# Moving the multiplication of the second attention's probabilities from DVE to GpSimd

## The chip, the cores and the metric

The kernel runs on all 8 cores of one Trainium2 chip. Each core takes 4 of the 32 batches and its own copy of all weights; no data goes between cores. A core has TensorE (PE, the matrix engine), DVE (VectorE), ScalarE (ACT), GpSimd (POOL) and SyncE (SP), which here only issues DMAs. The metric is the device time in microseconds of the slowest core.

## The reference

For each batch `x` is 128 rows of 256 values. Four blocks are added to it in turn, each with a tanh gate. The change lies in the third, a cross attention with 16 heads of 64 values:

```python
x = x + tanh(g_xattn[0]) * L0_xattn(layernorm(x), ctx, ctx)      # 8 heads of 32
x = x + tanh(g_ffn[0]) * L0_ffn(layernorm(x), ...)
x = x + tanh(g_xattn[1]) * L1_xattn(layernorm(x), ctx, ...)      # 16 heads of 64
x = x + tanh(g_ffn[1]) * L1_ffn(layernorm(x), ...)               # 32 experts, 8 chosen, 2 shared

def L1_xattn(x, context, ...):
    q = layernorm(x) @ w_q;  k, v = split(context @ w_kv)
    attn = softmax(q * SCALE @ k)        # 128x128 for each of 16 heads
    out = (attn @ v) @ w_out + b_out
    return out * tanh(gate)
```

The softmax is exp(score - maximum), divided by its row sum; the division is done as a multiplication with the inverse of the sum.

## The kernel before, in words

Everything is written out by hand: each engine has a block with its instructions in a fixed order, and semaphores tie them together. No scheduler changes that order. The kernel has three parts: the first attention with the dense block and the projections (to about 75 us), the second attention (to about 126 us), and the router with 34 experts (to the end). The projections, the output projection and the experts use products in three passes, for which each operand is split into a high part (ScalarE) and a low part (GpSimd or DVE, a subtraction).

The second attention (class Attention1) runs over 8 steps u, one for half of the heads of one batch: 8 heads of 128x128. The tile `probs` has two places, for even and odd u. In a step:

- TensorE computes the scores into two PSUM banks (`scores`, line 638). DVE takes the negative maxima of 8 heads (`maxima`, line 689, two instructions).
- ScalarE takes the exponentials in 8 instructions of 128x128 with the row sums on the side (`exponentials`, line 729). They wait until TensorE has transposed the probabilities of step u-2 from the same place.
- DVE takes the inverse of the 8 sums (line 697) and multiplies the whole place, 128x1024, in one instruction (line 699); the inverse is one value per row and head, repeated over 128 columns. This is `normalised`; it raises `scaled`.
- TensorE waits for `scaled` and transposes the 8 blocks into banks 4 and 5 (`transposed_probs`, line 646). DVE copies bank 4 (line 705), ScalarE bank 5 (line 736).
- TensorE multiplies with the values into bank 6 (`values`, line 665), ScalarE copies out the high part (`high_output`, line 744), and DVE the low part (`low_output`, line 710).
- TensorE projects with the output weights (`projected`, 12 matmuls of lines 62 to 64 for a share), in shares that lie behind steps 2, 4, 5, 6 and 7.

TensorE's order in step u is: transposes of u, scores of u+3, shares of the projection, values of u. DVE's is: copy of bank 4 for u, `normalised` of u+1, maxima of u+3, then at some steps the residual and the statistics of a batch, and `low_output` of u. ScalarE's is: copy of bank 5 for u, exponentials of u+2, `high_output` of u, and at steps 3 and 5 the high part of the first two experts' weights (line 988).

In these steps GpSimd has only small work: the inverse deviation for three batches (lines 163 and 166), the low part of the router's input (`router.low`, line 817) at steps 3, 6 and 7, and the low part of the weights of the first two experts (`weights_low`, line 1008, "the splits" below) at the end of steps 3 and 5, each as soon as ScalarE has the high part. The split of the first two experts and the router's low parts of the first two batches are what the first expert's products wait for at step 7.

Of the kernel before, what the change touches and what calls it, by code (L numbers as in the profile page):

```python
# [14 lines left out]
ALU = mybir.AluOpType  # L15
# [5 lines left out]
P = 128  # L21
# [325 lines left out]
class Attention0:  # L347
# [79 lines left out]
    def inverse_sums(self, dve, b):  # L427
        s = self.sem
        dve.wait_ge(s["exp_done"], b * 2 + 2)
        dve.reciprocal(self.rinv[:, b, :], self.rsum[:, b, :]).then_inc(s["inverse_done"], 1)  # L430
# [175 lines left out]
class Attention1:  # L606
# [84 lines left out]
                                    X, ALU.max, negate=True)  # L691
        ins.then_inc(s["max_ready"], 1)

    def normalised(self, dve, u):
        s, par = self.sem, u % 2
        dve.wait_ge(s["exp_done"], 2 * (u + 1))
        dve.reciprocal(self.rinv[:, par, :], self.rsum[:, par, :]).then_inc(s["inverse_done"], 1)
        dve.wait_ge(s["inverse_done"], u + 1)
        dve.tensor_tensor(self.pr[:, par], self.pr[:, par], self.rinv[:, par, :].unsqueeze(2).broadcast_to([P, 8, P]),  # L699
                          ALU.mult).then_inc(s["scaled"], 1)  # L700

    def copy_probs0(self, dve, u):
        s = self.sem
# [377 lines left out]
def build(nc, a):  # L1081
    with ExitStack() as ctx:
# [12 lines left out]
        a1 = Attention1(k, w, proj, ffn, router, sem, sb)  # L1095
# [27 lines left out]
        @block.sync  # L1123
        def _(sp):
            k.load_x_and_constants(sp)
            for p in range(NP):
                k.load_context(sp, p)
            w.load(sp, w.KEY)
            k.load_more_constants(sp)
            for c in (w.VALUE, w.QUERY, w.OUT):  # L1130
                w.load(sp, c)
            for e in range(NE):
                ex.load(sp, e)
            ex.store(sp)

        @block.gpsimd
        def _(pool):
            k.set_constants(pool)
            def low(chunk, quarters):
                for q in quarters:  # L1140
                    w.low(pool, chunk, q)


            for b in range(NB):
                norm0.inverse_deviation(pool, b)
            w.context_low(pool, 0)
            a0.mask_keys_pool(pool, 2)
            low(w.KEY, range(4))
            a0.mask_keys_pool(pool, 3)
            low(w.VALUE, range(4))  # L1150
            norm1.inverse_deviation(pool, 0)
            norm1.inverse_deviation(pool, 1)
            low(w.QUERY, range(0, 2))
            ffn.hidden_biases(pool)
            k.gate_biases(pool)
            low(w.QUERY, range(2, 3))
            w.context_low(pool, 1)
            low(w.QUERY, range(3, 4))

            ffn.add_bias(pool, 0)  # L1160
            ffn.add_bias(pool, 1)
            norm1.inverse_deviation(pool, 2)
            ffn.add_bias(pool, 2)
            low(w.OUT, range(0, 2))
            norm1.inverse_deviation(pool, 3)
            ffn.add_bias(pool, 3)
            norm2.inverse_deviation(pool, 0)
            low(w.OUT, range(2, 4))
            a1.add_bias(pool, 0)
            a1.add_bias(pool, 1)  # L1170
            norm2.inverse_deviation(pool, 1)
            a1.add_bias(pool, 2)
            a1.add_bias(pool, 3)

            for u in range(a1.STEPS):
                if u in normed_in:
                    router.low(pool, normed_in[u])
                if u in updated_in:
                    norm3.inverse_deviation(pool, updated_in[u])
                if u in first_splits:  # L1180
                    ex.weights_low(pool, first_splits.index(u))
            norm3.inverse_deviation(pool, NB - 1)
            for e in range(len(first_splits), RING):
                ex.weights_low(pool, e)

            for e in range(EARLY):
                ex.hidden_low(pool, e)
                if e >= 2:
                    ex.weights_low(pool, e - 2 + RING)
            for e in range(EARLY - 2 + RING, NE):  # L1190
                ex.weights_low(pool, e)

        @block.vector
        def _(dve):
            def copy_units(units):
                for i in units:
                    if not by_act(i):
                        proj.copy(dve, False, i)
# [97 lines left out]
            a1.maxima(dve, 0)  # L1296
            a1.maxima(dve, 1)
            copy_units(q1[0:2])
            a1.normalised(dve, 0)
            copy_units(q1[2:4])  # L1300
            a1.maxima(dve, 2)
            for u in range(a1.STEPS):
                a1.copy_probs0(dve, u)
                if u in normed_in:
                    norm3.apply(dve, normed_in[u])
                if u + 1 < a1.STEPS:
                    a1.normalised(dve, u + 1)
                if u + 3 < a1.STEPS:
                    a1.maxima(dve, u + 3)
                if u in updated_in:  # L1310
                    b = updated_in[u]
                    a1.residual(dve, b)
                    dve.wait_ge(a1.sem["added"], b + 1)
                    norm3.moments(dve, b)
                a1.low_output(dve, u)
# [273 lines left out]
```

## Time and profile before

| | |
|---|---|
| median of the runs shown | 281.82 us (276.55 and 287.08) |
| profiled execution, its own time | 277.02 us |
| its span, core 4, the slowest of 8 | 275.2 us |
| spans of the 8 cores | 270.6 to 275.2 us |
| mean granted TensorE clock of the cores | 0.987 to 0.999 of full speed |
| ScalarE busy over the span | 147.1 us (53%) |
| chain of work that ended last | PE 67%, DVE 18%, ACT 5% |

The page shows one execution on its slowest core. The time of an execution and its span differ by what lies before the first and after the last instruction, here 1.8 us. A busy share over the whole span mixes three parts of the kernel that have different limits, so what the change meets has to be read from the 42 us in which the second attention runs. In a timeline row stand start, duration, engine, source line, operation, output and inputs with their shapes, how many instructions are merged, and in brackets how long the engine was idle just before and what released it. A duration includes the start and the drain of an instruction, so the next one of the same engine can start some 0.08 us before the end that a row gives.

### The profile page before, as it was taken

Reading aid. Unit: us, or ns where it says so; the run is one execution under the profiler, and the core shown is the slowest. Engines: PE = TensorE matmul, PEld = TensorE weight load, DVE = VectorE, ACT = ScalarE, POOL = GpSimd, SP = SyncE. Lnnn points to the kernel's source line nnn. Section 1 sums busy time; section 2 is a strip of 40 time slices with the busy share of each in tenths; the row PEclk is TensorE's granted clock in tenths of the full one; section 3 lists DMA queues with packets and bytes.
Section 4 is the critical chain, followed back from the end, with each engine's and each line's share of the span. In section 5 each row is a group of like instructions: output and inputs, shape, how many; then the busy total and the mean of one; then the engine's idle time right before and its main releaser. Section 6 shows DMA issues by size and latency. Waiting matters only on the chain.

```text
span 275.2 us, 4757 instructions; the slowest of 8 cores (270.6 to 275.2 us)
## 1 busy us (share of the span) xinstructions
PE 249.0 (90%) x1672; PEld 214.2 (78%) x1672; DVE 196.1 (71%) x399; ACT 147.1 (53%) x388; POOL 121.9 (44%) x114
## 2 busy tenths in 40 slices
PE   0799998888799898996999999999999999999994
PEld 0357987777688787896778888888888888888893
DVE  1564648978578989946998676686676776766766
ACT  2788775366369969644245543543544534534420
POOL 2579794514400013528247965435435345345200
PEclk9997999999999999999999999999999999999999
DMA  5965220000050001012301442332322323321002
GB/s 129 290 216 156 67 87 1 2 0 0 2 173 2 2 0 57 15 50 69 102 0 60 118 140 88 114 90 84 114 76 99 114 75 100 114 69 48 0 0 76
DMA packets 7734, 20.64 MB, mean 75 GB/s; under 512 B 800, under 2 KB 2464, under 8 KB 7200
## 3 DMA queue, kind: packets, MB, share of 16 engines
q1 hardware_dynamic: 7712, 20.36, 24.4%
q8 instruction: 13, 0.21, 0.3%
q14 instruction: 9, 0.07, 0.1%
HBM read 19.83 MB, written 0.52 MB: 74 GB/s over the span
## 4 chain that ended last, share of the span: by engine, by line
PE 67%; DVE 18%; ACT 5%; issue 4%; DMA 2%; POOL 1%; DVEq 1%; SPq 0%; ACTq 0%
PE bank L62 19%; PE bank L63 18%; PE bank L64 18%; PE bank L387 3%; DVE a_update L581 3%; DVE probs L699 3%; DMA ctxT<-in_ctxT 2%; DVE x_normed L172 2%; ACT probs L729 2%; PE bank L402 2%; PE bank L646 2%; PE bank L412 1%; DVE x_resident L1042 1%; DVE a_oT_low L710 1%; DVE probsT L705 1%
## 5 line engine op out<-in xcount | busy, mean ns | idle before, releaser
L1008 POOL TENSOR_TENSOR w_low<-w_raw,w_high 128x768 fp32r<-128x768 f32 x34 | 63.1, 1857 | 53.6 <-ACT w_high L988 53.6
L1002 ACT ACTIVATE gu_high<-gu 128x512 fp32r<-128x512 f32 x34 | 21.5, 632 | 74.9 <-PE bank L64 62.1
L1042 DVE SCALAR_TENSOR_TENSOR x_resident<-bank,combine,x_resident 128x256 f32<-128x256 f32 x136 | 56.3, 477 | 0.0
L62 PE MATMUL bank<-hT_high,w_high 128*128 128x512 f32 (+1 forms) x144 | 55.4, 385 | 0.2 <-issue 0.2
L63 PE MATMUL bank<-hT_high,w_low 128*128 128x512 f32 (+1 forms) x144 | 54.8, 381 | 0.0
L64 PE MATMUL bank<-hT_low,w_high 128*128 128x512 f32 (+1 forms) x144 | 54.5, 379 | 0.0
L1018 DVE TENSOR_TENSOR gu<-silu,bank 128x512 f32<-128x512 f32 x34 | 23.4, 688 | 36.7 <-ACT silu L995 35.0
L62 PE MATMUL bank<-w_high,gu_high 128*128 128x256 f32 x136 | 38.5, 283 | 1.0 <-POOL gu_low L1027 0.7
L64 PE MATMUL bank<-w_low,gu_high 128*128 128x256 f32 x136 | 38.2, 281 | 0.0
L63 PE MATMUL bank<-w_high,gu_low 128*128 128x256 f32 x136 | 38.2, 281 | 0.0
L64 PEld LDWEIGHTS bank<-hT_low,w_high 128*128 128x128 f32 x144 | 27.0, 188 | 5.5
L62 PEld LDWEIGHTS bank<-hT_high,w_high 128*128 128x128 f32 x144 | 27.0, 188 | 5.2 <-DVE gu L1018 0.7
L63 PEld LDWEIGHTS bank<-hT_high,w_low 128*128 128x128 f32 x144 | 27.1, 188 | 3.9
L988 ACT ACTIVATE w_high<-w_raw 128x768 fp32r<-128x768 f32 x34 | 28.2, 836 | 0.0
L62 PEld LDWEIGHTS bank<-w_high,gu_high 128*128 128x128 f32 x136 | 25.5, 188 | 3.3 <-POOL gu_low L1027 1.6
L63 PEld LDWEIGHTS bank<-w_high,gu_low 128*128 128x128 f32 x136 | 25.5, 188 | 1.2
L64 PEld LDWEIGHTS bank<-w_low,gu_high 128*128 128x128 f32 x136 | 26.0, 191 | 0.0
L216 POOL TENSOR_TENSOR attn_w_low<-attn_w_raw,attn_w_high 128x512 fp32r<-128x512 f32 x16 | 20.6, 1310 | 11.8 <-ACT attn_w_high L211 11.6
L729 ACT ACTIVATE probs<-bank,a_minus_max 128x128 f32<-128x128 f32 x64 | 22.7, 404 | 2.0 <-DVE a_minus_max L689 2.0
L163 POOL TENSOR_TENSOR n_veps<-n_mv,eps 128x1 f32<-128x1 f32 x12 | 2.7, 226 | 46.0 <-DVE n_mv L154 46.0
L995 ACT ACTIVATE silu<-bank 128x512 f32<-128x512 f32 x34 | 20.2, 594 | 1.4 <-PE bank L64 1.4
L1027 DVE TENSOR_TENSOR gu_low<-gu,gu_high 128x512 fp32r<-128x512 f32 x26 | 17.7, 680 | 0.0
(148 smaller groups left out, 507.9 us busy)
## 6 DMA issues: line engine op xcount, KB each, us to landing
w_raw<-in_experts SPq DMA_DIRECT2D x34, 384.0 KB, 3.1
attn_w_raw<-in_attn_w SPq DMA_DIRECT2D x4, 1024.0 KB, 8.7
constants_b<-in_pack_b SPq DMA_DIRECT2D x1, 607.0 KB, 12.4
x_resident<-in_x SPq DMA_DIRECT2D x2, 256.0 KB, 4.2
ctxT<-in_ctxT SPq DMA_DIRECT2D x2, 256.0 KB, 6.5
ctx<-in_ctx SPq DMA_DIRECT2D x2, 256.0 KB, 7.7
out_x<-x_resident SPq DMA_DIRECT2D x4, 128.0 KB, 1.8
constants_a<-in_pack_a SPq DMA_DIRECT2D x1, 68.5 KB, 3.3
```

Of the source, the lines that this page charges most:

```text
L62: pe.matmul(out, ah, bh, start=first, stop=False)
L63: pe.matmul(out, al, bh, start=False, stop=False)
L64: return pe.matmul(out, ah, bl, start=False, stop=last)
L216: pool.tensor_tensor(self.l[c][:, at], self.raw[:, c % 2, at], self.h[c][:, at].bitcast(F32), ALU.subtract)\
L729: ins = act.activation(self.pr[:, par, hh, :], self.k.bank[2 * par + e][:, m * P:m * P + P], ACT.Exp, bias=self.nmax[:, par, m, e:e + 1], ...
L988: act.activation(self.wh[:, r, :], self.raw[:, e % RAW, :], ACT.Copy).then_inc(self.high_done, 1)
L995: act.activation(self.silu[:, e % 2], self.BG[e % 2][:], ACT.Silu).then_inc(s["silu_done"], 1)
L1002: act.activation(self.gh[:, e % 2], self.gu[:, e % 2], ACT.Copy).then_inc(s["hi_done"], 1)
L1008: pool.tensor_tensor(self.wl[:, r, :], self.raw[:, e % RAW, :], self.wh[:, r, :].bitcast(F32), ALU.subtract)\
L1018: dve.tensor_tensor(self.gu[:, e % 2], self.silu[:, e % 2], self.BU[e % 2][:], ALU.mult)\
L1027: eng.tensor_tensor(self.gl[:, e % 2], self.gu[:, e % 2], self.gh[:, e % 2].bitcast(F32), ALU.subtract)\
L1042: dve.scalar_tensor_tensor(xb, self.BY[e % 2][b // 2][:, b % 2 * D:b % 2 * D + D], self.router.comb[:, b, e:e + 1], xb, ALU.mult, ALU.add)\
```

## The change

`normalised` is divided in two. DVE keeps the reciprocal (`inverse_sums`), in the place where the pair stood. GpSimd gets the multiplication, with the same operands and shape. For the semaphores: GpSimd waits for `inverse_done`, and DVE, from step 2 on, waits for the multiplication of two steps earlier before it overwrites the inverse sums.

```diff
-    def normalised(self, dve, u):
+    def inverse_sums(self, dve, u):
         s, par = self.sem, u % 2
         dve.wait_ge(s["exp_done"], 2 * (u + 1))
+        if u >= 2:
+            dve.wait_ge(s["scaled"], u - 1)
         dve.reciprocal(self.rinv[:, par, :], self.rsum[:, par, :]).then_inc(s["inverse_done"], 1)
-        dve.wait_ge(s["inverse_done"], u + 1)
-        dve.tensor_tensor(self.pr[:, par], self.pr[:, par], self.rinv[:, par, :].unsqueeze(2).broadcast_to([P, 8, P]),
-                          ALU.mult).then_inc(s["scaled"], 1)
+
+    def normalised(self, pool, u):
+        s, par = self.sem, u % 2
+        pool.wait_ge(s["inverse_done"], u + 1)
+        pool.tensor_tensor(self.pr[:, par], self.pr[:, par], self.rinv[:, par, :].unsqueeze(2).broadcast_to([P, 8, P]),
+                           ALU.mult).then_inc(s["scaled"], 1)
...
+            a1.normalised(pool, 0)
             for u in range(a1.STEPS):
+                if u + 1 < a1.STEPS:
+                    a1.normalised(pool, u + 1)
                 if u in normed_in:
                     router.low(pool, normed_in[u])
...
                 if u + 1 < a1.STEPS:
-                    a1.normalised(dve, u + 1)
+                    a1.inverse_sums(dve, u + 1)
```

In GpSimd's queue the multiplications stand ahead of the other work of a step. Before, this is its order from step 2 to step 6 (lines as in the kernel before; `w_low` is a split):

```order
L163 TENSOR_TENSOR n3_veps<-n3_mv,eps 128x1
L166 TENSOR_TENSOR n3_rstd<-n3_veps,minus_half 128x1
L817 TENSOR_TENSOR hT_low<-hT,hT_high 128x2x128
L1008 TENSOR_TENSOR w_low<-w_raw,w_high 128x768
L163 TENSOR_TENSOR n3_veps<-n3_mv,eps 128x1
L166 TENSOR_TENSOR n3_rstd<-n3_veps,minus_half 128x1
L1008 TENSOR_TENSOR w_low<-w_raw,w_high 128x768
L817 TENSOR_TENSOR hT_low<-hT,hT_high 128x2x128
```

After, in the numbering of the changed kernel, it is this; the first row stands for the multiplications of steps 0 to 3, the next ones are those of steps 4, 5 and 6, and 7:

```order
L704 TENSOR_TENSOR probs<-probs,a1_inverse_sum 128x1024 x4
L163 TENSOR_TENSOR n3_veps<-n3_mv,eps 128x1
L166 TENSOR_TENSOR n3_rstd<-n3_veps,minus_half 128x1
L704 TENSOR_TENSOR probs<-probs,a1_inverse_sum 128x1024
L822 TENSOR_TENSOR hT_low<-hT,hT_high 128x2x128
L1013 TENSOR_TENSOR w_low<-w_raw,w_high 128x768
L704 TENSOR_TENSOR probs<-probs,a1_inverse_sum 128x1024 x2
L163 TENSOR_TENSOR n3_veps<-n3_mv,eps 128x1
L166 TENSOR_TENSOR n3_rstd<-n3_veps,minus_half 128x1
L1013 TENSOR_TENSOR w_low<-w_raw,w_high 128x768
L704 TENSOR_TENSOR probs<-probs,a1_inverse_sum 128x1024
L822 TENSOR_TENSOR hT_low<-hT,hT_high 128x2x128
```

The multiplication of step 5 stands right behind the first split, and that of step 7 right behind the second.

On DVE the same stretch of steps 1 and 2 before (the place of `probs` is multiplied between the reciprocal and the maxima):

```order
L705 COPY probsT<-bank4 128x512
L697 RECIPROCAL a1_inverse_sum<-a1_row_sum 128x8
L699 TENSOR_TENSOR probs<-probs,a1_inverse_sum 128x1024
L689 TENSOR_REDUCE a1_minus_max<-bank0 128x4
L689 TENSOR_REDUCE a1_minus_max<-bank1 128x4
L710 TENSOR_TENSOR a1_oT_low<-bank6,a1_oT_high 128x512
```

and after:

```order
L710 COPY probsT<-bank4 128x512
L699 RECIPROCAL a1_inverse_sum<-a1_row_sum 128x8
L689 TENSOR_REDUCE a1_minus_max<-bank0 128x4
L689 TENSOR_REDUCE a1_minus_max<-bank1 128x4
L715 TENSOR_TENSOR a1_oT_low<-bank6,a1_oT_high 128x512
```

Nothing else of DVE's order moved, and the orders of TensorE, ScalarE and SyncE are the same.

## Rows read from the trace of the kernel before

**Rows 1.** The page's head and first part: busy time, share, instructions.
```profile
span 275.2 us, 4757 instructions; the slowest of 8 cores (270.6 to 275.2 us)
PE 249.0 (90%) x1672; PEld 214.2 (78%) x1672; DVE 196.1 (71%) x399; ACT 147.1 (53%) x388; POOL 121.9 (44%) x114
```

**Rows 2.** Second attention: us; busy of PE, PEld, DVE, ACT, POOL; clock; DMA; GB/s.
```profile
84.00:126.00 42.00, 39.04 (x408) 34.57 (x406) 35.39 (x59) 32.01 (x129) 9.64 (x14) 1.00 0.07 20
```

**Rows 3.** What TensorE waited for, 84 to 126 us: total, times, longest.
```profile
PE bank L646 <- DVE probs L699: 1.8, 5, 0.8
PE bank L665 <- DVE probsT L705: 0.7, 1, 0.7
```

**Rows 4.** Timeline of TensorE: transposes of probabilities T(1) to T(7), scores, values.
```profile
87.41 1.09 PE L646 MATMUL bank<-constants_a,probs 128*128 128x128 f32 x8
88.55 1.16 PE L638 MATMUL bank<-kT,qT 64*128 64x128 f32 x16
...
90.41 1.09 PE L665 MATMUL bank<-probsT,v 128*64 128x128 f32 x16 [0.69 <-DVE probsT L705]
91.73 1.09 PE L646 MATMUL bank<-constants_a,probs 128*128 128x128 f32 x8 [0.23 <-DVE probs L699]
...
97.92 1.09 PE L646 MATMUL bank<-constants_a,probs 128*128 128x128 f32 x8
...
101.70 1.09 PE L646 MATMUL bank<-constants_a,probs 128*128 128x128 f32 x8 [0.18 <-DVE probs L699]
...
107.27 1.09 PE L646 MATMUL bank<-constants_a,probs 128*128 128x128 f32 x8 [0.75 <-DVE probs L699]
...
111.03 1.09 PE L646 MATMUL bank<-constants_a,probs 128*128 128x128 f32 x8 [0.22 <-DVE probs L699]
...
116.63 1.09 PE L646 MATMUL bank<-constants_a,probs 128*128 128x128 f32 x8 [0.41 <-DVE probs L699]
```

**Rows 5.** Timeline of DVE: reciprocals and multiplications.
```profile
90.22 0.19 DVE L697 RECIPROCAL a_inverse_sum<-a_row_sum 128x8 f32<-128x8 f32 x1
90.45 1.22 DVE L699 TENSOR_TENSOR probs<-probs,a_inverse_sum 128x1024 f32<-128x1024 f32 x1
...
94.22 1.23 DVE L699 TENSOR_TENSOR probs<-probs,a_inverse_sum 128x1024 f32<-128x1024 f32 x1
...
98.02 0.18 DVE L154 BATCH_NORM_AGGREGATE n_mv<-n_stats 128x2 f32<-128x6 f32 x1
...
100.19 0.20 DVE L697 RECIPROCAL a_inverse_sum<-a_row_sum 128x8 f32<-128x8 f32 x1
...
104.38 2.83 DVE L699 TENSOR_TENSOR probs<-probs,a_inverse_sum 128x1024 f32<-128x1024 f32 x1
...
113.73 2.84 DVE L699 TENSOR_TENSOR probs<-probs,a_inverse_sum 128x1024 f32<-128x1024 f32 x1
```

**Rows 6.** Timeline of GpSimd: one inverse deviation, the two splits.
```profile
98.28 0.19 POOL L163 TENSOR_TENSOR n_veps<-n_mv,eps 128x1 f32<-128x1 f32 x1 [25.16 <-DVE n_mv L154]
...
104.30 1.83 POOL L1008 TENSOR_TENSOR w_low<-w_raw,w_high 128x768 fp32r<-128x768 f32 x1
...
113.66 1.83 POOL L1008 TENSOR_TENSOR w_low<-w_raw,w_high 128x768 fp32r<-128x768 f32 x1 [0.66 <-ACT w_high L988]
```

**Rows 7.** GpSimd's instructions by form: busy us, mean ns, idle before.
```profile
L486 POOL TENSOR_TENSOR qT<-ctxT,constants_a 128x512 f32<-128x512 f32 x4 | 4.3, 1086 | 0.0
...
L750 POOL TENSOR_TENSOR x_plus_bias<-x_resident,gated_bias 128x256 f32<-128x256 f32 x4 | 2.9, 737 | 0.0
...
L124 POOL TENSOR_TENSOR gated_bias<-constants_b,gates_tanh 128x256 f32<-128x256 f32 x1 | 0.6, 613 | 0.0
...
L123 POOL TENSOR_TENSOR gates_tanh<-gates_tanh 128x1 f32<-128x1 f32 x1 | 0.2, 190 | 0.0
```

**Rows 8.** Timeline, an early stretch: GpSimd beside DVE work on PSUM.
```profile
16.88 2.50 POOL L216 TENSOR_TENSOR attn_w_low<-attn_w_raw,attn_w_high 128x512 fp32r<-128x512 f32 x2 [1.67 <-ACT attn_w_high L211]
...
17.80 0.68 DVE L424 TENSOR_REDUCE a_minus_max<-bank 128x4 f32<-128x512 f32 x1
```

More of the change, by code:

```diff
@@ L1298, in _ @@
             copy_units(q1[0:2])
-            a1.normalised(dve, 0)
+            a1.inverse_sums(dve, 0)
             copy_units(q1[2:4])
```

## The prediction

> **What bounds the kernel now.** I read the page's first part and then went to the stretch in which the changed code runs. Over the whole span TensorE is busy 90%, DVE 71% and GpSimd 44% [rows 1]. The eight steps of the second attention, from the first transposes of probabilities to the last normalisation, lie between 84 and 126 us. In those 42 us TensorE is busy 39.04 us and DVE 35.39 us, while GpSimd works 9.64 us [rows 2]; the granted clock is 1.00 throughout. So GpSimd has room, and TensorE is nearly the bound. The waits of TensorE in this stretch say what it lacks: 1.8 us in five waits for the multiplication on DVE (line 699), and 0.7 us in one wait for a PSUM copy [rows 3]. The reader is to see two things here. First, no relief of DVE can give back more than about 2.5 us, under 1% of the time. Second, the multiplication is already what TensorE waits for at five of eight steps, so a slower one is felt at once, where no other work of TensorE covers it.
>
> I call T(u) the eight transposes of step u (line 646), which wait for the multiplication of step u, M(u). T(1), T(2), T(3), T(4), T(5), T(6) and T(7) start at 87.41, 91.73, 97.92, 101.70, 107.27, 111.03 and 116.63 [rows 4].
>
> **What is removed.** Eight multiplications leave DVE, six of 1.22 to 1.23 us and two of 2.83 and 2.84 us [rows 5]. The two long ones start at 104.38 and 113.73. Beside them stand GpSimd's weight splits, from 104.30 and 113.66, of 1.83 us each [rows 6]. The first split ends at 106.13, and the long multiplication at 107.21, 1.08 us later; so DVE got nothing done while GpSimd ran. The Trainium skill, page "SBUF — State Buffer", section "SBUF: two separate sides", says that the pair of SBUF ports that DVE and GpSimd share is an exclusive lock held for a whole instruction, for DVE instructions with two SBUF inputs among others; by this rule the trace agrees. The change takes this collision away. It does not take away the wait, because both instructions then stand in one queue: the order shows M(5) right behind the first split and M(7) right behind the second.
>
> **What is added: one GpSimd instruction of 128x1024 per step.** The trace has no such row. The nearest are the ones whose second operand is also one value repeated: 0.613 us for 128x256 (line 124) and 1.086 us for 128x512 (line 486, two of whose four were next to DVE work). A GpSimd instruction on one element takes 0.190 us [rows 7]. Per element that is (0.613 - 0.190)/256 = 1.65 ns and (1.086 - 0.190)/512 = 1.75 ns. For 1024 elements: 0.19 + 1024 x 1.65 to 1.75 ns = 1.88 to 1.98 us; I take 1.93. The upper bound is from a row with two full operands: 0.737 us for 128x256 (line 750), (0.737 - 0.190)/256 = 2.14 ns, so 2.38 us. The lower bound is DVE's own 1.22 us. The multiplication has one full and one repeated operand, as lines 124 and 486 have nearly, which is why I stay near the low rows.
>
> The handoff: DVE's statistics at 98.02 last 0.18 us [rows 5] and GpSimd starts on them at 98.28 [rows 6], 0.08 us after their end. From a multiplication to TensorE it takes 91.73 - (90.45 + 1.22) = 0.06 us, and I take the same from GpSimd. So before, T followed the reciprocal's start by 0.23 + 1.22 + 0.06 = 1.51 us (90.22 to 91.73). After, it is 0.19 + 0.08 + 1.93 + 0.06 = 2.26 us, which is 0.75 us more at each step that nothing covers.
>
> **Step by step on TensorE.** M(0) ended before T(0) was due, and it is covered. T(1) moves from 87.41 to 88.16. Then come 1.09 us of transposes and 1.16 us of scores, the latter at 88.55 before, so the values could start at 90.41. That is when they started before, after a gap of 0.69 us for a PSUM copy that does not hang on M(1) [rows 4]. This gap covers M(1), only just.
>
> T(2): its reciprocal (90.22) is behind that same copy and doesn't move. T(2) goes from 91.73 to 92.48, +0.75. Behind it TensorE has scores, two shares of the projection and the values without a gap, so T(3) moves by 0.75 with it. M(3) was done at 94.22 + 1.23 = 95.45, 2.5 us before T(3); it is covered.
>
> T(4) waited 0.18 us for M(4). Its reciprocal, at 100.19, follows the values of step 2 through ScalarE and DVE and is now at 100.94; T(4) is at 100.94 + 2.26 = 103.20, +1.50.
>
> T(5): the first split hangs on ScalarE work behind T(3), which is 0.75 late, so it runs from 105.05 to 106.88. M(5) stands behind it, although its reciprocal is ready by then. T(5) is at 106.88 + 1.93 + 0.06 = 108.87, +1.60.
>
> T(6): DVE no longer loses 1.6 us at M(5), so this reciprocal comes about 1.2 us after T(5), at 110.07, and M(6) is ready for TensorE at 112.33. TensorE comes free at 111.03 - 0.22 + 1.60 = 112.41. It is covered, and the old gap closes.
>
> T(7): the second split waits for ScalarE, which waits for the values of step 5, which are 1.60 late. It runs from 115.26 to 117.09, and M(7) behind it. T(7) is at 117.09 + 1.93 + 0.06 = 119.08, +2.45.
>
> Behind T(7) TensorE has work without a gap until the last normalisation, so the 2.45 us pass to the end. Written with m for the instruction's duration, T(2) adds m - 1.18, and T(5) and T(7) add m - 1.08 each: the sum is 3m - 3.34 us, 2.45 at 1.93 and 3.80 at 2.38. The expert stage is not touched. The profiled execution took 277.02 us with a span of 275.2; 277.02 + 2.45 = 279.5 us. The median shown, 281.82, is that of 276.55 and 287.08; the profiled time lies by the lower one, and I forecast on that footing.
>
> **Costed at nothing.** The reciprocals stay. The new wait of DVE for "scaled" of two steps earlier is met long before, since T of that step needed it. The maxima come some 1.2 us earlier on DVE; ScalarE is not waiting for them here, so they give nothing. What DVE does beside M(u) is mostly on PSUM: with GpSimd busy from 16.88 for 2.50 us, DVE's reduction of a PSUM bank at 17.80 took its usual 0.68 us [rows 8]. Were that cover gone, each step would put up to 1.9 us of DVE behind GpSimd. The splits and the low parts of the router's input in GpSimd's queue move behind multiplications; the first expert's product needs the low part that follows M(7), and that instruction has the size of line 750's, 0.74 us [rows 7], and fits under the 1.09 us of T(7).
>
> **Rivals.** Rival 1. The instruction costs as much as one with two full operands. Then m is 2.38 and the time 277.02 + 3.80 = 280.8 us. Against it stand the two rows with a repeated operand [rows 7]. The Trainium skill, page "GPSIMD Engine Reference", section 3.1, measures 4497 ns for a tensor_tensor of 2048 elements per partition, about 2.6 cycles each, a limit of reading two operands; by half of this, an estimate of 2.3 us, the result would be 280.6 us. 14%.
>
> Rival 2. Nothing covers: T(1), T(3) and T(6) pay too, for instance because ScalarE follows each late T in a cycle that I drew too loosely. Five steps pay 0.75 and T(5) and T(7) pay m - 1.08 = 0.85: 3.75 + 1.70 = 5.45, so 282.5 us. 10%.
>
> Rival 3. Slower by over 2%: GpSimd's instruction itself is far longer than its rows let expect. By 3m - 3.34 the bound of 5.54 us is passed at m = 2.96 us; at 3.2 us it is 283.3. No row of GpSimd comes near this per element [rows 7]. 6%.
>
> Rival 4. Faster: DVE's relief counts and GpSimd's length does not. All five waits for the multiplication and the one for the copy vanish: 277.02 - 2.5 = 274.5 us at best. It needs m below 1.1 us, or multiplications started that much earlier, which the reciprocals' places forbid. 8%, with most of it between 275 and 277.
>
> **How the numbers follow.** My forecast has 62%, and its own range is 278.5 to 280.2. The range from 276.5 to 283.0 leaves out half of rivals 3 and 4 each, and adds 0.5 us above rival 2 for the spread between executions (276.55 and 277.02). A difference of 2%, 5.5 us, is about what a measurement of this kernel can tell from none. Faster by over that needs more than all the waits there are: 2%. Slower: rival 3 and almost half of rival 2, 10%. The rest, 88%, is no change.
>
> **What would show it.** In the changed kernel the GpSimd instruction takes 1.9 to 2.0 us where it runs alone. T(4) waits about 0.9 us for GpSimd, T(5) about 0.8, T(7) about 1.5, T(6) nothing; M(5) and M(7) start at the end of a split, not at a reciprocal. TensorE's idle time between 84 and 128 us grows by about 2.4 us, and the expert stage is as long as before. It is wrong if m is above 2.2 us, if T(1), T(3) or T(6) waits, or if DVE rows on PSUM stretch beside GpSimd.

## The result, and the profile after

The changed kernel takes 1.0115 times as long as the kernel before, with a 95% interval of 1.0089 to 1.0141: by 277 us that is 3.2 us more, 2.5 to 3.9. The medians are 280.82 us (11 runs) and 277.35 us (10 runs); both include executions in which two or more cores ran at a lower clock throughout, and this ratio and all ratios and medians below leave those out. The profiled execution took 280.25 us, 3.23 more than the 277.02 of before. The forecast was 279.5 us, 2.5 more on the footing of the profiled execution, and no change beyond 2%. It lay below the 281.82 us that was shown as the median of before, while the kernel got slower; this median was of two executions, and the larger number of runs puts it at 277.35.

The page of the slowest core, core 0, with its head, first part, granted clock by fortieths of the span, and the group of the moved multiplication (busy us, mean ns, idle before):

```profile
span 278.4 us, 4763 instructions; the slowest of 8 cores (274.6 to 278.4 us)
...
PE 251.0 (90%) x1672; PEld 217.5 (78%) x1672; DVE 184.2 (66%) x391; ACT 147.3 (53%) x388; POOL 136.3 (49%) x122
...
PEclk9997999999999999998699999999999999999999
...
L704 POOL TENSOR_TENSOR probs<-probs,a_inverse_sum 128x1024 f32<-128x1024 f32 x8 | 15.2, 1897 | 18.8 <-DVE a_inverse_sum L699 18.8
```

DVE's share falls from 71% to 66% and GpSimd's rises from 44% to 49% [rows 1]. The GpSimd instruction takes 1.897 us. The clock line has an 8 and a 6 at the start of the expert stage.

What TensorE waited for from 84 to 129 us, in total, times and longest:

```profile
PE bank L646 <- POOL probs L704: 4.8, 5, 1.4
```

Before it was 1.8 us in five waits, and 0.7 for a PSUM copy [rows 3]. So TensorE's waits grew by 2.3 us. Its timeline, T(0) to T(7), with the gap for M(u) in brackets:

```profile
84.00 1.09 PE L646 MATMUL bank<-constants_a,probs 128*128 128x128 f32 x8
...
88.14 1.09 PE L646 MATMUL bank<-constants_a,probs 128*128 128x128 f32 x8 [0.79 <-POOL probs L704]
...
90.43 1.09 PE L665 MATMUL bank<-probsT,v 128*64 128x128 f32 x16
92.46 1.10 PE L646 MATMUL bank<-constants_a,probs 128*128 128x128 f32 x8 [0.94 <-POOL probs L704]
...
98.64 1.09 PE L646 MATMUL bank<-constants_a,probs 128*128 128x128 f32 x8
...
103.14 1.09 PE L646 MATMUL bank<-constants_a,probs 128*128 128x128 f32 x8 [0.90 <-POOL probs L704]
...
108.77 1.09 PE L646 MATMUL bank<-constants_a,probs 128*128 128x128 f32 x8 [0.80 <-POOL probs L704]
...
112.30 1.09 PE L646 MATMUL bank<-constants_a,probs 128*128 128x128 f32 x8
...
118.90 1.09 PE L646 MATMUL bank<-constants_a,probs 128*128 128x128 f32 x8 [1.41 <-POOL probs L704]
```

Beside [rows 4], each T stands within 0.2 us of where the prediction put it. T(7) follows T(0) by 34.90 us on this core and by 34.89 to 34.97 on all eight; before it was 32.65. The values of step 1 stand at 90.43, for 90.41 before: their gap has only moved ahead of T(1). GpSimd's timeline shows both multiplications that stand behind a split:

```profile
105.02 1.84 POOL L1013 TENSOR_TENSOR w_low<-w_raw,w_high 128x768 fp32r<-128x768 f32 x1
106.81 1.90 POOL L704 TENSOR_TENSOR probs<-probs,a_inverse_sum 128x1024 f32<-128x1024 f32 x1
...
115.16 1.83 POOL L1013 TENSOR_TENSOR w_low<-w_raw,w_high 128x768 fp32r<-128x768 f32 x1 [1.35 <-ACT w_high L993]
116.95 1.89 POOL L704 TENSOR_TENSOR probs<-probs,a_inverse_sum 128x1024 f32<-128x1024 f32 x1
```

The last router transposes, which wait for the last normalisation, stand at 129.81 us on core 0, where the kernel before had them at 127.53 on its core 4 (the two T(0) are at 84.00 and 83.98). That is 2.28 us. The row of before:

```profile
127.53 0.44 PE L775 MATMUL bank<-constants_a,x_normed 128*128 128x128 f32 x2 [1.80 <-DVE x_normed L172]
```

The spans differ by 278.4 - 275.2 = 3.2 us. So 0.9 us came behind this point, where the change touches nothing. The stretches from 126 us (us; busy of PE, PEld, DVE, ACT, POOL with instructions; granted clock; DMA share; GB/s) show what is different there. Before, core 4:

```profile
126.00:131.00 5.00, 2.92 (x22) 2.73 (x23) 3.43 (x3) 2.25 (x5) 5.00 (x3) 1.00 0.40 99
131.00:136.00 5.00, 4.63 (x27) 3.48 (x25) 4.76 (x14) 1.69 (x3) 1.40 (x2) 1.00 0.42 137
136.00:141.00 5.00, 4.63 (x25) 3.52 (x25) 4.68 (x22) 1.12 (x2) 1.29 (x1) 1.00 0.00 0
```

After, core 0:

```profile
126.00:131.00 5.00, 2.82 (x23) 2.51 (x23) 2.72 (x4) 1.82 (x4) 3.90 (x4) 0.97 0.08 8
131.00:136.00 5.00, 5.00 (x23) 5.00 (x24) 4.11 (x9) 2.16 (x3) 2.37 (x2) 0.50 0.75 216
136.00:141.00 5.00, 5.00 (x27) 4.46 (x26) 4.72 (x14) 1.11 (x2) 1.28 (x1) 0.84 0.03 12
```

The granted clock is 0.50, the lower of TensorE's two levels (1.2 and not 2.4 GHz), from 131 us for almost 7 us. What TensorE did before it fell was to stand idle for 1.8 us:

```profile
127.73 0.28 PE L64 MATMUL bank<-hT_low,w_high 128*128 128x256 f32 x1
129.81 0.44 PE L780 MATMUL bank<-constants_a,x_normed 128*128 128x128 f32 x2 [1.80 <-DVE x_normed L172]
```

The kernel before has the same wait of 1.80 us there on core 4, and the clock did not fall behind it. TensorE waits there for the last normalisation on DVE (line 172), and this instruction is itself far longer than others of its kind. On core 0 after, first one with no GpSimd work beside it, then the last one, beside three splits of GpSimd:

```profile
100.59 0.40 DVE L172 TENSOR_SCALAR x_normed<-x_resident,n_mv,n_rstd 128x256 f32<-128x256 f32 x1
...
127.81 5.57 POOL L1013 TENSOR_TENSOR w_low<-w_raw,w_high 128x768 fp32r<-128x768 f32 x3
127.87 1.88 DVE L172 TENSOR_SCALAR x_normed<-x_resident,n_mv,n_rstd 128x256 f32<-128x256 f32 x1 [0.93 <-POOL n_rstd L166]
```

Both kernels have this, so it does not explain their difference, but by these rows most of the 1.8 us, 1.88 - 0.40 = 1.5 us as an estimate, looks like one more collision with a split. No run here moved these splits, so this is not shown.

The DVE product of the seventh expert shows what the lower clock costs. On core 4 before it starts at 153.96, 26.4 us behind the last router transposes; on core 0 after it starts at 157.06, 27.25 us behind them. First before, then after:

```profile
153.96 0.69 DVE L1018 TENSOR_TENSOR gu<-silu,bank 128x512 f32<-128x512 f32 x1 [0.34 <-ACT silu L995]
...
157.06 0.69 DVE L1023 TENSOR_TENSOR gu<-silu,bank 128x512 f32<-128x512 f32 x1 [1.17 <-ACT silu L1000]
```

The 3.2 us are thus 2.3 in the second attention and 0.8 to 0.9 at the start of the experts. The experiments ask about both.

### The profile page after: what moved, and what is told of

The parts are those of the page before. It is cut to its first block, busy times and chain, and to the rows that moved or that the text cites. A ratio compares the mean times of both kernels' runs of the same rounds, so it can differ in the third digit from the quotient of the medians.

```text
span 278.4 us, 4763 instructions; the slowest of 8 cores (274.6 to 278.4 us)
## 1 busy us (share of the span) xinstructions
PE 251.0 (90%) x1672; PEld 217.5 (78%) x1672; DVE 184.2 (66%) x391; ACT 147.3 (53%) x388; POOL 136.3 (49%) x122
## 4 chain that ended last, share of the span: by engine, by line
PE 72%; DVE 10%; ACT 6%; POOL 4%; issue 4%; DMA 2%; DVEq 1%; SPq 0%; ACTq 0%; POOLq 0%
PE bank L62 20%; PE bank L63 20%; PE bank L64 20%; PE bank L387 3%; DVE a_update L581 3%; ACT probs L734 3%; DVE x_normed L172 2%; DMA ctxT<-in_ctxT 2%; POOL probs L704 2%; PE bank L646 2%; PE bank L402 1%; POOL w_low L1013 1%; PE bank L412 1%; DVE x_resident L1047 1%; PE bank L665 1%
## 5 line engine op out<-in xcount | busy, mean ns | idle before, releaser
L62 PE MATMUL bank<-hT_high,w_high 128*128 128x512 f32 (+1 forms) x144 | 56.5, 392 | 0.0
L63 PE MATMUL bank<-hT_high,w_low 128*128 128x512 f32 (+1 forms) x144 | 56.0, 389 | 0.0
L64 PE MATMUL bank<-hT_low,w_high 128*128 128x512 f32 (+1 forms) x144 | 55.6, 386 | 0.0
L64 PEld LDWEIGHTS bank<-hT_low,w_high 128*128 128x128 f32 x144 | 28.2, 196 | 5.6
L62 PEld LDWEIGHTS bank<-hT_high,w_high 128*128 128x128 f32 x144 | 28.3, 197 | 4.2
L63 PEld LDWEIGHTS bank<-hT_high,w_low 128*128 128x128 f32 x144 | 28.4, 197 | 3.9
L704 POOL TENSOR_TENSOR probs<-probs,a_inverse_sum 128x1024 f32<-128x1024 f32 x8 | 15.2, 1897 | 18.8 <-DVE a_inverse_sum L699 18.8
```

The lines of the kernel that those rows point to most:

```text
L62: pe.matmul(out, ah, bh, start=first, stop=False)
L63: pe.matmul(out, al, bh, start=False, stop=False)
L64: return pe.matmul(out, ah, bl, start=False, stop=last)
L704: pool.tensor_tensor(self.pr[:, par], self.pr[:, par], self.rinv[:, par, :].unsqueeze(2).broadcast_to([P, 8, P]), ALU.mult).then_inc(s["sc ...
```

## The experiments

In all of them T(0) to T(7) is read on all eight cores, as is the time from the last router transposes to the seventh expert's product, called E below (the seventh of 34 such products, counted from the first; where an expectation says eighth, this one is meant). Cores whose clock is at 0.50 for about 6 us or more behind the last wait are called "long"; there E is 26.8 to 27.3 us. On all others, also those whose clock falls for some 3.4 us only, E is 26.4 or 26.5.

**1. The kernel before once more.** No edit.

> The kernel before, unchanged, for a second profile of all eight cores. Theory A (the time after the second attention got longer because TensorE's clock is granted lower right behind it, and this comes with the waits that the change adds): few of the eight cores show a granted clock well under 1.00 between 126 and 141 us, as in the first profile (three of eight), and from T(0) to T(7) it takes 32.65 us on each core. Rival B (the lower clock is chance that has nothing to do with the kernel): the number of such cores is as often seven of eight as three.

T(7) follows T(0) by 32.62 to 32.70 us on the eight cores. Three cores show a lower clock behind the last router transposes, as in the first profile, here each for 3.4 us, and none is long. So 6 of 16 cores of the kernel before have a lower clock there and 1 of them is long; in the changed kernel it is 7 of 8 and 4. This is the number that theory A names, though two profiles of eight cores can't rule out rival B. The kernel took 275.89 us in this one execution, which gives no ratio.

**2. TensorE kept busy in the waits for GpSimd.**

```diff
+                for _ in range({1: 5, 2: 6, 4: 6, 5: 5, 7: 9}.get(u, 0)):
+                    pe.matmul(k.bank[4][:, 0:P], k.ca("ident"), proj.kT[:, 1, 0, 0:P], start=True, stop=True)
                 a1.transposed_probs(pe, u)
```

> The changed kernel with 5 to 9 extra matmuls of 128x128 on TensorE ahead of its transposes in steps 1, 2, 4, 5 and 7, where TensorE stands idle for GpSimd; their output is overwritten and used by nothing. They take about 0.13 us each and fit into the waits, so T(7) stays 34.9 us behind T(0) by every theory. Theory A (the waits bring the lower clock, which costs up to 0.8 us between the router and the eighth expert): the clock stays at 1.00 between 126 and 141 us on most cores, the eighth expert's product on DVE is 26.4 and not 27.2 us behind the last router transposes, and the time falls by about 0.8 us, to 279.5. Rival B (chance, or the one 1.8 us wait at the last normalisation alone): as many cores as in the changed kernel show a lower clock, and the time is that of the changed kernel, 280.2.

A filling matmul took 0.23 us and not 0.13, so they did not fit: T(7) came 36.5 us behind T(0), 1.6 more than in the changed kernel. Yet the ratio is 1.0116 (1.0087 to 1.0145), that of the changed kernel. Four of eight cores keep 1.00, four have the short stretch, none is long; E is 26.4 or 26.5 on all eight. Against the kernel before, T(7) is 3.9 us later, and the interval, 2.4 to 4.0 us, just reaches that; against the changed kernel the 1.6 us more stand beside 0.8 us less in E. So the time does not contradict the rows, but it can't bear out theory A's 279.5 either. This doesn't settle the clock, since the edit moved the rest as well.

**3. The splits behind the multiplications.**

```diff
                 if u in normed_in:
                     router.low(pool, normed_in[u])
+                if u == 4:
+                    ex.weights_low(pool, 0)
+                if u == 6:
+                    ex.weights_low(pool, 1)
                 if u in updated_in:
                     norm3.inverse_deviation(pool, updated_in[u])
-                if u in first_splits:
-                    ex.weights_low(pool, first_splits.index(u))
```

> The changed kernel with the two weight splits moved in GpSimd's queue behind the multiplication of steps 5 and 7. Theory of the queue (M(5) and M(7) lose their time behind the splits): T(5) starts when TensorE is free, about 108.0 and no longer 108.8; T(7) is 32.5 to 32.8 us behind T(0) and no longer 34.9. That takes back 2.2 us, so 277.0 to 278.0 us, depending on the clock behind it. Rival (what costs is the length of the GpSimd instruction at each step, and the splits only stand in time that is lost anyway): T(7) stays over 34 us behind T(0), and the time is over 279 us.

T(7) follows T(0) by 33.27 to 33.33 us, 1.6 less than in the changed kernel and 0.65 more than in the kernel before. The ratio is 1.0022 (1.0003 to 1.0040). GpSimd's timeline, core 4:

```profile
104.61 1.90 POOL L704 TENSOR_TENSOR probs<-probs,a_inverse_sum 128x1024 f32<-128x1024 f32 x1
106.47 1.81 POOL L1013 TENSOR_TENSOR w_low<-w_raw,w_high 128x768 fp32r<-128x768 f32 x1
109.66 1.90 POOL L704 TENSOR_TENSOR probs<-probs,a_inverse_sum 128x1024 f32<-128x1024 f32 x1 [1.39 <-DVE a_inverse_sum L699]
```

M(5) starts on its reciprocal and T(5) no longer waits. The theory of the queue holds and its rival falls, but I had hoped for 0.5 us more: T(6) now waits 0.73 us, since it is the step whose cover was the lateness of T(5). Of the 2.3 us, 1.6 are the place in the queue. The 0.65 us that are left are a balance: the instruction's length makes T(2) and T(4) 0.7 us later each, and the 0.8 us of the collision are gone (experiment 4). All eight cores have a short stretch of some 3.4 us and none a long one, and E is 26.4 or 26.5 throughout.

**4. The kernel before without the collision.** Multiplication on DVE as before; GpSimd's splits wait for it.

```diff
+                if u == 4:
+                    pool.wait_ge(a1.sem["scaled"], 6)
+                    ex.weights_low(pool, 0)
+                if u == 6:
+                    pool.wait_ge(a1.sem["scaled"], 8)
+                    ex.weights_low(pool, 1)
                 if u in updated_in:
                     norm3.inverse_deviation(pool, updated_in[u])
-                if u in first_splits:
-                    ex.weights_low(pool, first_splits.index(u))
```

> The kernel before, multiplication on DVE, but GpSimd starts the two weight splits only when the multiplication of steps 5 and 7 is done. Theory of the lock (a DVE instruction with two SBUF inputs does nothing while GpSimd runs): all eight multiplications take 1.22 us, the waits of 0.75 and 0.41 us at T(5) and T(7) go, T(7) comes 31.8 us behind T(0) and not 32.65, and the time is 276.2 us where the kernel before has 277.0. Rival (the 2.8 us were not on the path, since ScalarE comes as late): T(7) stays 32.6 us behind T(0) and the time is 277.0.

All eight multiplications take 1.22 to 1.23 us, also those that took 2.83 and 2.84 [rows 5]; core 2:

```profile
103.31 1.23 DVE L699 TENSOR_TENSOR probs<-probs,a_inverse_sum 128x1024 f32<-128x1024 f32 x1
...
112.35 1.23 DVE L699 TENSOR_TENSOR probs<-probs,a_inverse_sum 128x1024 f32<-128x1024 f32 x1
```

T(7) follows T(0) by 31.83 to 31.90 us, 0.8 less, as the theory said. With the splits behind the multiplication in both kernels, the multiplication on GpSimd makes T(7) 33.3 - 31.9 = 1.4 us later. But the ratio is 1.0001 (0.9980 to 1.0022): nothing reached the end. Five of eight cores are long, with E at 26.8 to 27.3; on core 2 the stretch from 131 us and the one before it read:

```profile
126.00:131.00 5.00, 4.62 (x24) 4.51 (x24) 3.31 (x7) 2.82 (x5) 3.23 (x2) 0.55 0.62 167
131.00:136.00 5.00, 5.00 (x24) 4.45 (x23) 4.75 (x13) 1.12 (x2) 1.28 (x1) 0.76 0.20 69
```

This kernel has fewer waits in the second attention than any so far and more long cores. So the theory of experiment 1, that the added waits there bring the lower clock, falls as the whole cause. The new one: the 1.8 us wait at the last normalisation brings it, and how long it stays low differs from kernel to kernel.

**5. The last wait filled, changed kernel.** The same edit is used in experiments 6, 7 and 9 to 12.

```diff
             ex.gate_and_up(pe, 1, 0, 2)
+            for _ in range(7):
+                pe.matmul(k.bank[6][:, 0:P], k.ca("ident"), k.ca("ident"), start=True, stop=True)
             router.transposed(pe, NB - 1)
```

> The changed kernel with 7 extra matmuls (0.23 us each, output used by nothing) in the 1.8 us in which TensorE waits for the last normalisation, ahead of the last router transposes. From T(0) to those transposes it stays 45.8 us by every theory. Theory G (this one wait brings the lower clock that begins within 3 us of it): no core shows a clock under 1.00 between 126 and 141 us, the eighth expert's product is 26.4 to 26.5 us behind the transposes on all cores, and the time falls by 0.5 to 0.9 us to about 279.5. Rival L (it needs idle time all over the stretch, so the waits of the second attention decide): some cores keep the lower clock, and the time stays 280.2.

No core shows a lower clock behind the wait, and E is 26.4 or 26.5 on all. The same stretches on core 0:

```profile
126.00:131.00 5.00, 4.20 (x34) 3.82 (x34) 2.99 (x3) 1.39 (x4) 5.00 (x4) 1.00 0.25 77
131.00:136.00 5.00, 5.00 (x32) 4.27 (x32) 4.76 (x14) 2.54 (x4) 1.51 (x2) 1.00 0.57 159
136.00:141.00 5.00, 4.63 (x25) 3.52 (x24) 4.72 (x17) 1.12 (x2) 1.33 (x2) 1.00 0.00 0
```

The ratio is 1.0079 (1.0051 to 1.0107), where the changed kernel has 1.0115; the median is 278.96 us. T(7) stays 34.9 us behind T(0).

**6. The last wait filled, kernel before.**

> The kernel before with the same 7 matmuls in the same wait. Theory G: no core with a lower clock there; as the kernel before has few long stretches of it (1 core of 16 in two profiles), the time is 276.5, within 0.3 of the kernel before, and the distance to the changed kernel with its wait filled is the 2.3 us of the second attention and no longer 3.2. Rival R (the rest of the 3.2 us is not of the clock): the distance stays 3.2 us.

The ratio is 0.9996 (0.9974 to 1.0018), and the median 276.70 us. One core has a short stretch, none a long one. The distance between experiments 5 and 6 is 278.96 - 276.70 = 2.26 us, which is the 2.25 to 2.3 us by which T(7) moved. This is what theory G expected and not what rival R did: with the clock out of play, the change costs what the second attention shows. The intervals of experiment 5 and of the changed kernel overlap between 1.0089 and 1.0107, so the share of the clock, 0.8 to 0.9 us, rests on E and the stretches of the profiles more than on the ratios.

Each profile is one execution, but the mean granted clock of each core is on record for every execution that a ratio uses. One stretch of 3.4 us at 0.50 takes 1.7/276 = 0.006 off a core's mean. Over all cores the mean is 0.991 in the kernel before (79 executions on four chips), 0.985 in the changed kernel (8) and 0.985 in experiment 4 (12); with the last wait filled it is 0.995 in experiment 5 (10), 0.996 in experiment 6 (12) and 0.997 in experiment 7 (10). So the changed kernel has, on average, about one stretch more on each core than the kernel before, and not by the chance of one profile: its executions have 0.982 to 0.989, those of the kernel before 0.985 to 0.996. The means do not say where in the kernel the stretches lie, but filling the last wait takes nearly all of the difference away. Experiment 2, which fills the earlier waits and not the last, has 0.992 (4): the earlier waits seem to have a part in it too.

**7. The last wait filled, kernel before without the collision.**

> The kernel before with the splits behind the multiplications of steps 5 and 7 (T(7) 31.87 us behind T(0)) and the 7 matmuls in the last wait. Theory G: the 0.8 us won in the second attention, which went to a long stretch at the lower clock on five of eight cores, now reaches the end: 275.8 us, 0.7 to 0.9 less than the kernel before. Rival R: it goes elsewhere, and the time stays 276.7.

No core shows a lower clock, and the ratio is 0.9948 (0.9925 to 0.9971). The 0.8 us that experiment 4 had won and not shown now reach the end, and somewhat more.

**8. Half of the multiplication.** GpSimd multiplies heads 0 to 3 only, so half of that work is left out.

```diff
-        pool.tensor_tensor(self.pr[:, par], self.pr[:, par], self.rinv[:, par, :].unsqueeze(2).broadcast_to([P, 8, P]),
-                           ALU.mult).then_inc(s["scaled"], 1)
+        pool.tensor_tensor(self.pr[:, par, 0:4], self.pr[:, par, 0:4],
+                           self.rinv[:, par, 0:4].unsqueeze(2).broadcast_to([P, 4, P]), ALU.mult).then_inc(s["scaled"], 1)
```

> The changed kernel with GpSimd multiplying only 4 of the 8 heads of a step; the other four stay without their inverse sums, so this leaves out half of that work. By the rows of GpSimd an instruction of 128x512 with a repeated operand takes 1.05 us. If the length of the instruction is what costs: T(2), T(4) come 1.38 us behind the reciprocal (before 1.51), T(5) and T(7) 0.06 + 1.05 us behind a split, so T(7) is 32.3 to 32.7 us behind T(0), and the time is 276.5 to 277.2. If it is the hand-over between engines or GpSimd's place in the queue, whatever the length, T(7) stays over 34 us behind T(0).

The view of line 704, core 6, with shortest, median and longest in ns:

```profile
L704 POOL TENSOR_TENSOR probs<-probs,a_inverse_sum x8: 1038/1040/1043, 80.7 to 114.4; 128x512 f32<-128x512 f32 x8
```

With m = 1.040 the prediction's 3m - 3.34 gives -0.22 us; T(7) follows T(0) by 32.31 to 32.38, 0.3 less than before. The ratio is 0.9991 (0.9967 to 1.0016). It is length that costs, and behind a split every microsecond of it. Three of eight cores are long here, with E at 26.8 to 27.0. The two lengths, 1.040 for 512 elements and 1.897 for 1024, give 1.67 ns an element and 0.18 us besides, which is what the small rows gave [rows 7].

**9. Experiments 3 and 5 together.**

> The changed kernel with the splits behind the multiplications of steps 5 and 7, and the 7 extra matmuls in the last wait. In the earlier run T(7) came 33.3 us behind T(0), 0.64 more than in the kernel before, and the clock cost nothing. So 277.3 us, 0.6 us over the kernel before. Against it: if the queue were not all that was left, it is the same as the changed kernel with the wait filled, 279.0.

T(7) follows T(0) by 33.28 to 33.31 us, E is 26.4 or 26.5, no core is long. The ratio is 1.0016 (0.9994 to 1.0037), or 0.4 us, with 0.65 us expected from T(7) and inside the interval. In its best order the multiplication on GpSimd still does not gain.

**10. The heads shared between both engines.** On top of experiment 9:

```diff
+        dve.wait_ge(s["inverse_done"], u + 1)
+        dve.tensor_tensor(self.pr[:, par, 0:4], self.pr[:, par, 0:4],
+                          self.rinv[:, par, 0:4].unsqueeze(2).broadcast_to([P, 4, P]),
+                          ALU.mult).then_inc(s["scaled0"], 1)
...
-        pool.tensor_tensor(self.pr[:, par], self.pr[:, par], self.rinv[:, par, :].unsqueeze(2).broadcast_to([P, 8, P]),
-                           ALU.mult).then_inc(s["scaled"], 1)
+        pool.tensor_tensor(self.pr[:, par, 4:8], self.pr[:, par, 4:8],
+                           self.rinv[:, par, 4:8].unsqueeze(2).broadcast_to([P, 4, P]), ALU.mult).then_inc(s["scaled"], 1)
...
-        pe.wait_ge(s["scaled"], u + 1)
+        pe.wait_ge(s["scaled0"], u + 1)
         for hh in range(8):
+            if hh == 4:
+                pe.wait_ge(s["scaled"], u + 1)
```

> As the run before, but DVE multiplies heads 0 to 3 and GpSimd heads 4 to 7 of each step, both as soon as the reciprocal is there; TensorE transposes the first four as soon as DVE has done its part. Theory of the lock (two instructions that both read two operands of SBUF on DVE and GpSimd never run side by side): DVE comes first and takes 0.68 us, GpSimd's row takes about 1.6 to 1.7 us, not 1.05, as it works only when DVE is done, and together they take about 1.8 us, more than DVE's 1.22 us for all eight heads. T(7) is 32.3 to 32.9 us behind T(0), the time 276.0 to 276.8, so over the 275.4 of the kernel before with splits behind and the wait filled. Rival (each engine has its own way to SBUF): GpSimd's rows are 1.05 us, the heads are done 1.3 us after the reciprocal, as fast as on DVE alone, T(7) is at 31.9 or less, and the time 275.4 or less.

Only one time of this run can be compared, 276.61 us, so it has no ratio; experiment 11 repeats it. The rows of core 0, DVE and GpSimd for step 2:

```profile
90.00 0.69 DVE L703 TENSOR_TENSOR probs<-probs,a_inverse_sum 128x512 f32<-128x512 f32 x1
...
90.05 1.54 POOL L710 TENSOR_TENSOR probs<-probs,a_inverse_sum 128x512 f32<-128x512 f32 x1 [2.79 <-DVE a_inverse_sum L701]
```

GpSimd's instruction starts 0.05 us after DVE's and takes 1.54 us, where the same size takes 1.04 us alone (experiment 8). It ends at 91.59, 0.90 us after DVE's at 90.69. So the two hardly run side by side, as the theory of the lock says: of its 1.04 us alone, all but 0.14 came after DVE's end. Its 1.54 us lie a little under the 1.6 to 1.7 that the theory gave. The Trainium skill, page "SBUF — State Buffer", section "SBUF: two separate sides", says that whichever of the two starts first has the shared pair of ports for its whole instruction, and by this rule the trace agrees: both directions now stand in rows, DVE held for GpSimd's 1.83 us in [rows 5] and GpSimd held here. The theory was wrong about T(7), which is at 31.71 to 31.75 on the six cores at a clock of 1.00 and not at 32.3 or more. TensorE can start on the four heads of DVE after 0.69 us, and the other four are ready when it comes to them or shortly after: the slowest of these transposes, at T(4), take 1.37 us in place of 1.09.

**11. The same once more, for its time.**

> The kernel with the heads shared between DVE and GpSimd once more, for its time. In its profile T(7) came 31.75 us behind T(0), 0.9 us less than in the kernel before and 0.12 less than with DVE alone and the splits behind; the clock cost nothing. So 275.7 us against 276.7 of the kernel before, a ratio of 0.996 to 0.997, and 0.1 us less than the run beside it. Against it: if work in the expert stage has come later, the ratio is 1.00.

The ratio is 0.9953 (0.9932 to 0.9975), or 1.3 us less than the kernel before. T(7) follows T(0) by 31.68 to 31.75 us, and no core is long.

**12. Experiment 7 once more, beside it.**

> The kernel before with the splits behind and the last wait filled once more, on the same chip as the run beside it: ratio 0.995 as in its first run. If that was chance of the chip, the ratio is 0.998 or more.

The ratio is 0.9981 (0.9957 to 1.0005). The expectation's own bound for "chance of the chip" was 0.998, so the 0.9948 of experiment 7 is not confirmed in its size; the two intervals overlap between 0.9957 and 0.9971. By T(7), at 31.83 to 31.88, it should be 0.8 us, or 0.997, and the mean of the two ratios is 0.9965. Experiment 11 stands below 1 by its interval and experiment 12 does not; their intervals overlap, so which of the two is the faster one stays open. Both are faster than the changed kernel.

## Why the prediction was wrong, and where it was right

Wrong was the step that says "The expert stage is not touched" and, with it, that the 2.45 us "pass to the end" and that "the expert stage is as long as before". The instructions were indeed the same, yet the stage took 0.9 us longer on the slowest core. The granted clock in [rows 2] was read for the stretch of the second attention alone; at its end TensorE stands idle for 1.8 us, and behind this wait the clock falls on some cores for some 3.4 us and on some for almost 7. Only the second costs time, up to 0.8 us: the first six expert products stand at the same distances on all cores, in a stretch where DVE works almost without a gap, and only from the seventh on are the long cores late. Of 16 cores of the kernel before 1 was long, of 8 in the changed kernel 4. Experiments 5 and 6 bear out that this is the rest: with the wait filled, E is 26.4 or 26.5 in the changed kernel, and the two kernels differ by 2.26 us. That the changed kernel has more of these stretches is not chance, as the clocks of all executions show (0.985 for 0.991). Why a kernel whose second attention ends 2.3 us later, or 0.8 us earlier (experiment 4), has more of them than the kernel before was not settled. Experiment 4 speaks against more idle time in the second attention as the whole cause; experiment 2, with less of it, has fewer stretches and no long core although it ends latest of all.

Wrong was also the footing of the forecast, the 277.02 us to which the sum was added, beside the times shown. I put 279.5 us against a median of 281.82, which reads as a faster kernel, and gave 88% to no change. On the profiled execution's footing the direction is right and the size is 2.5 for 3.2 us, 0.9% for 1.15%; but the number that was given lies under the median it stood beside, while the changed kernel took 280.82 where the kernel before took 277.35. The text should have said that it forecasts a slower kernel, about 1%, with the interval of a comparison able to tell this: the intervals here are 0.2 to 0.3% wide to either side and not 2%.

The steps inside the second attention, one by one:
- The instruction's length, 1.93 us from 1.65 to 1.75 ns an element: measured 1.897. Rival 1 (2.38) and rival 3 (2.96) fall. The estimate of 2.3 us, worked out from the 4497 ns of the Trainium skill's page "GPSIMD Engine Reference", section 3.1, was too high for this form: with one operand repeated along the row, 1.9 us was measured, and the measurement decides.
- The collision: right, and shown from both sides in experiments 4 and 10. The change removed it and put both instructions in one queue, and 1.6 of the 2.3 us are that (experiment 3).
- T(1) covered: right in its effect, wrong in its sign in the trace. It waits 0.79 us, though I wrote that a wait there would refute me; this contradicted my own step, which moved T(1) by 0.75 us. The values behind it start at 90.43, for 90.41 before.
- T(2), T(4), T(5) and T(7): 92.46, 103.14, 108.77 and 118.90 for 92.48, 103.20, 108.87 and 119.08. T(7)'s shift is 2.25 us for 2.45; the instruction is 0.03 us shorter at three steps, and 0.04 us are saved each time that one GpSimd instruction follows another.
- T(3) and T(6) wait for nothing: right. Rival 2 falls.
- Rival 4, a gain from DVE's relief: DVE lost 6% of its work in the span (196.1 to 184.2 us busy), and none of the T(u) got earlier by it.

## What to carry to other kernels

An engine with idle time is not a free place for work that another one waits for: what counts is how long after its input the result is ready, and what stands ahead of it in the queue. Here 0.75 us more for each of eight instructions cost 2.3 us behind two 1.83 us splits. In the right place of the queue it cost 0.65 us against the kernel before, and 1.4 against the kernel before with its splits in the right place too. Moving the splits behind the multiplication is the change that the same rows suggest, and it leaves the multiplication on DVE; its 0.8 us reached the end only with the last wait filled (experiments 4, 7 and 12).

When a stretch gets longer or shorter, look for the next wait of TensorE behind it and read the granted clock of all eight cores there, as the slowest core decides and a won or lost microsecond can come back out of it.

## What the runs showed of the hardware that I had not expected

Within 3 us behind a single wait of 1.8 us, in a stretch in which TensorE was otherwise nearly always busy, its clock fell to 0.50, on some cores and not on others of the same execution. Seven matmuls of 0.23 us in that wait kept the stretches behind it at 1.00 on nearly all cores: in the profiles of experiments 5 to 7, 9, 11 and 12, which are 48 cores, two have a short stretch and none a long one. The stretches at 0.50 behind this wait came in two lengths, about 3.4 and about 6.8 us.

In the long run of the experts, the cores of one execution have one of two paces, whatever the kernel. With the clock at 1.00 throughout, the last expert's product comes 138.0 us behind the last router transposes on some cores and 139.2 on others; in the kernel before, cores 0, 4 and 6 had the latter, in the kernel after cores 0, 3, 5 and 7 had the slower pace. A long core adds its 0.8 to 0.9 us to either: 138.8 us on cores 1 and 6 of the kernel after, 140.1 on cores 0 and 5. Those two are its slowest, with spans of 278.4 and 278.2 us, as they have both. The cause of the 1.2 us was not looked for.
